# The last layer's shared experts right behind each batch's norm, the routed experts from the dealing out on, the gathers beside the last attention units

## The diff under test

The row of expert steps is cut in parts with starts and rates of their own. Layer 3's shared units of batch b start 10 quarters behind that batch's `READY3` (40 for the last batch), at 2.0 steps a quarter; its routed units start 74 quarters behind `READY3[3]`, at 1.9 steps. By the code's arithmetic the shared units of batches 0 to 2 fall in quarters 226 to 274, those of batch 3 in 335 to 351, the routed units in 369 to 473. The gathers follow 4 quarters later in both layers, 0.95 a quarter; layer 3's end at about quarter 517 of 568. `READY3` is now computed: (208, 225, 242, 295) for (208, 231, 255, 295). The shared weights are loaded at layer 2's unit 50, the routed ones two pieces a quarter instead of one. Features of all batches use one PSUM bank, and two of the four value parts of batches 1 and 2 move by a quarter.

```diff
-    READY3 = (208, 231, 255, 295)
-    FEATURES3 = (2, 2, 3, 4)
+    FEATURES3 = (2, 2, 2, 2)
...
-    def expert_steps(lx):
+    def expert_steps(lx, part):
         nsh, G, ni = len(shared[lx]), groups[lx], items[lx]
-        steps = [[("hidden", 0)], [("gated", 0)]]
-        for i in range(ni):
+        first, end = ((0, ni), ((0, nsh), (nsh, ni))[part])[lx]
+        steps = [[("rows", r)] for r in (0, 2) if first]
+        steps += [[("turned", first + u)] for u in range(2) if first]
+        steps += [[("hidden", first)], [("gated", first)]]
+        for i in range(first, end):
...
+    def gather_steps(lx):
+        pairs = 16 * topk[lx]
+        return [([("combine", i - 6)] if i >= 6 else []) + ([("gather", i)] if i < pairs else []) for i in range(pairs + 6)]
+
+    def spread(layer, steps, at, rate, earliest=lambda task: 0):
+        credit = 0.0
+        for tasks in steps:
+            while credit < 1.0 or at <= max([earliest(t) for t in tasks], default=0):
+                credit = min(credit + rate, 1.0 + rate)
+                at += 1
+            credit -= 1.0
+            plan[layer].setdefault(divmod(at - 1, 4), []).extend(tasks)
+        return at
...
-    plan = {2: spread(expert_steps(0), 17, 2.3), 3: spread(expert_steps(1), 27, 2.25)}
+    last = spread(2, expert_steps(0, 0), 68, 2.3)
+    assert spread(2, gather_steps(0), last + 4, 0.95) <= 4 * STEPS
+    added = [max(4 * n + i for (n, i), tasks in plan[2].items() for t in tasks if t[0] == "combine" and t[1] // 16 == b) for b in range(4)]
+    READY3 = [max(added[b], 4 * (16 * b + 25) + 2, 4 * (48 + LAG) - 9) + 1 for b in range(4)]
...
+    def earliest(task):
+        if task[0] != "hidden" or task[1] >= len(shared[1]):
+            return 0
+        b = task[1] // 8
+        return READY3[b] + (10 if b < 3 else 40) - 4 * LEAD
+
+    spread(3, expert_steps(1, 0), READY3[0] + 18 - 4 * LEAD, 2.0, earliest)
+    last = spread(3, expert_steps(1, 1), READY3[3] + 74 - 4 * LEAD, 1.9)
+    assert spread(3, gather_steps(1), last + 4, 0.95) <= 4 * STEPS
...
     def both(step, expert_step, beside_step, early_step):
...
+                for layer, m in ((2, n), (3, n - LEAD)):
+                    for task in plan[layer].get((m, i), ()):
+                        expert_step(layer - 2, task)
...
+                if layer == 2 and n == 50:
+                    shared3()
+            at_ = 4 * n + i - ROUTE_LATE[layer] - LOAD_FROM
+            for piece in range(at_, at_ + 1) if lx == 0 else range(2 * at_, 2 * at_ + 2):
+                weights(lx, piece)
```

More of the change, by code:

```diff
@@ L283, in build @@
     LAG, STEPS, LEAD = 6, 64 + 8 + 6, 64
-    READY3 = (208, 231, 255, 295)
-    FEATURES3 = (2, 2, 3, 4)
-    SPLIT3 = READY3[0] + 16
+    FEATURES3 = (2, 2, 2, 2)
     def early3():
@@ L339, in beside @@
                 for i in range(4):
-                    slot(16 * (b - 1) + lag + (0, 0, 1, 1)[i], (3, 3, 0, 0)[i], "values", b, i)
+                    late = b < 3 and i > 1
+                    slot(16 * (b - 1) + lag + late, 0 if late else 3, "values", b, i)
         return todo
@@ L357, in group @@
         return (layer, g) if g >= 0 else (layer - 1, g + 16)
-    early = early3()
     prep_steps = {0: 5, 2: 4, 3: 4}
@@ L373, in expert_steps @@
             r = G * (i - nsh + 4)
-            steps.append(([("rows", r)] if r >= 0 and r % 2 == 0 and r < ntiles[lx] else []) + [("hturned", i)])
-            steps.append([("hidden", i + 1)] if i + 1 < ni else [])
-            steps.append(([("gated", i + 1)] if i + 1 < ni else []) + ([("turned", i + 2)] if nsh <= i + 2 < ni else []))
+            fetch = [("rows", r)] if end > nsh and r >= 0 and r % 2 == 0 and r < ntiles[lx] else []
+            steps.append([("hturned", i)])
+            steps.append(fetch + ([("hidden", i + 1)] if i + 1 < end else []))
@@ L377, in expert_steps @@
+            steps.append(([("gated", i + 1)] if i + 1 < end else []) + ([("turned", i + 2)] if nsh <= i + 2 < end else []))
             steps.append([("down", i)])
-        steps += [[] for _ in range(10)]
+        return steps
+    def gather_steps(lx):
         pairs = 16 * topk[lx]
[L380 to L395, removed]
-    plan = {2: spread(expert_steps(0), 17, 2.3), 3: spread(expert_steps(1), 27, 2.25)}
@@ L398, in build @@
-    assert not plan[2][1]
+        return [([("combine", i - 6)] if i >= 6 else []) + ([("gather", i)] if i < pairs else []) for i in range(pairs + 6)]
[8 more added lines that the diff above has]
+        return at
@@ new lines, in build @@
+    plan = {2: {}, 3: {}}
+    last = spread(2, expert_steps(0, 0), 68, 2.3)
+    assert spread(2, gather_steps(0), last + 4, 0.95) <= 4 * STEPS
+    added = [max(4 * n + i for (n, i), tasks in plan[2].items() for t in tasks if t[0] == "combine" and t[1] // 16 == b) for b in range(4)]
+    READY3 = [max(added[b], 4 * (16 * b + 25) + 2, 4 * (48 + LAG) - 9) + 1 for b in range(4)]
+    SPLIT3 = READY3[0] + 16
+    early = early3()
+    def earliest(task):
[3 more added lines that the diff above has]
+        return READY3[b] + (10 if b < 3 else 40) - 4 * LEAD
@@ L401, in build, with both @@
+    spread(3, expert_steps(1, 0), READY3[0] + 18 - 4 * LEAD, 2.0, earliest)
+    last = spread(3, expert_steps(1, 1), READY3[3] + 74 - 4 * LEAD, 1.9)
+    assert spread(3, gather_steps(1), last + 4, 0.95) <= 4 * STEPS
     LOGITS, ROUTE_FROM, GATE_AT, EXP_AT, RANK_AT, RANK_DONE, SCATTER_FROM, LOAD_FROM = (0, 2), 3, 4, 18, 24, 26, 30, 45
     ROUTE_LATE = {2: 0, 3: READY3[3] + 8 - 4 * LEAD}
-    def both(step, beside_step, early_step, rest):
+    def both(step, expert_step, beside_step, early_step):
@@ L414, in both @@
                     early_step(*task)
-        for task in plan[3][1]:
-            rest(1, task)
     between = {}
@@ L791, in expert_step @@
                     n, wgu, f, down, be = shared[lx][i]
+                    if lx:
+                        wait_xt(3, n // 4)
                     ins = mm(bank[bk][:, 0:2 * f], XT[:, 128 * n:128 * n + 128], wgu, True, lx == 0)
@@ L835, in expert_step @@
                 i = task[1]
-                bk = 3 + i % 2
                 G, f = (1, shared[lx][i][2]) if i < nsh else (G, f)
@@ L839, in expert_step @@
                 nc_ = f // m
+                bk = 3 + i % 2
                 claim(bk)
@@ L882, in step @@
                 ranks(lx, layer)
-            for task in plan[layer][0].get((n, i), ()):
-                expert_step(lx, task)
         def beside_step(layer, n, i):
@@ L980, in pe_program @@
             prep2(0, i)
-        both(step, beside_step, early3, expert_step)
+        both(step, expert_step, beside_step, early3)
     def dve_program(dve):
@@ L1306, in expert_step @@
                 v = bank[bk][:, 0:2 * f * G].rearrange("p (g c k) -> p g c k", g=G, c=2)
-                hb = HB[:, i % 2, 0:f * G].rearrange("p (g k) -> p g k", g=G)
+                hb, gate, up = HB[:, i % 2, 0:f * G].rearrange("p (g k) -> p g k", g=G), v[:, :, 0, :], v[:, :, 1, :]
                 dve.wait_ge(TANH, lx, i)
-                e.scalar_tensor_tensor(out=hb, in0=hb, scalar=1.0, in1=v[:, :, 0, :], op0=ALU.add, op1=ALU.mult).then_inc(*GATED.up())
+                e.scalar_tensor_tensor(out=hb, in0=hb, scalar=1.0, in1=gate, op0=ALU.add, op1=ALU.mult).then_inc(*GATED.up())
                 dve.wait_last(GATED)
-                e.tensor_tensor(hb, hb, v[:, :, 1, :], ALU.mult).then_inc(*GATED.up(lx, i))
+                e.tensor_tensor(hb, hb, up, ALU.mult).then_inc(*GATED.up(lx, i))
             elif name == "down":
@@ L1318, in expert_step @@
                     x_last(n)
-                    dve.wait_ge(ROUTE, "done", lx)
+                    if lx == 0:
+                        dve.wait_ge(ROUTE, "done", 0)
                     e.scalar_tensor_tensor(out=X[:, n, :], in0=o[:, 0:128], scalar=0.5 if lx else SG[:, n:n + 1], in1=X[:, n, :],
@@ L1761, in expert_step @@
                 bk = 3 + i % 2
+                act.wait_ge(HID, lx, i)
                 G, f = (1, shared[lx][i][2]) if i < nsh else (G, f)
-                v = bank[bk][:, 0:2 * f * G].rearrange("p (g c k) -> p g c k", g=G, c=2)
-                act.wait_ge(HID, lx, i)
                 if i >= 2:
                     act.wait_ge(HTURN, lx, i - 2)
+                v = bank[bk][:, 0:2 * f * G].rearrange("p (g c k) -> p g c k", g=G, c=2)
                 e.activation(HB[:, i % 2, 0:f * G].rearrange("p (g k) -> p g k", g=G), v[:, :, 0, :], ACT.Tanh, scale=0.5).then_inc(*TANH.up(lx, i))
@@ L2009, in step @@
                 scatter(layer - 2, at_)
-            for task in plan[layer][0].get((n, i), ()):
-                expert_step(layer - 2, task)
         def beside_step(layer, n, i):
@@ L2113, in step @@
                     bias_parts()
-            weights(lx, 4 * n + i - ROUTE_LATE[layer] - LOAD_FROM)
-            for task in plan[layer][0].get((n, i), ()):
-                expert_step(lx, task)
+                if layer == 2 and n == 50:
[3 more added lines that the diff above has]
```

(14 more changed lines are left out.)

## The computation

```python
xn = layernorm(x)                      # layer 3
x = x + attention(xn) + moe(xn)        # both read xn, so they can run side by side

def moe(xf):                           # 2048 tokens x 128
    topi = top_2(xf @ Wg)              # 16 experts
    gates = softmax(where(mask(topi), xf @ Wg, -inf))
    for e in range(16):                # H = 256; only the chosen ones are computed by the kernel
        y += ((silu(xf @ W1[e] + b1[e]) * (xf @ W11[e] + b11[e])) @ W2[e] + b2[e]) * gates[:, e]
    z = silu(xf @ Ws1 + bs1) * (xf @ Ws11 + bs11) @ Ws2 + bs2    # shared, width 512
    return y + z
```

## The kernel as it stood

| what | before |
|---|---|
| median of 3 runs | 1892.79 us |
| profiled execution, its own time | 1892.57 us |
| its span | 1890.7 us |
| TensorE busy | 1388.2 us (73%) |
| VectorE busy | 1310.1 us (69%) |
| ScalarE busy | 956.3 us (51%) |
| GpSimd busy | 298.9 us (16%) |
| chain that ended last | PE 47%, DVE 34%, issue 8%, ACT 6% |

### Its profile

One profiled execution on the slowest core, in us unless ns is written; L12 is line 12 of the kernel. 1 busy time (PEld: TensorE's weight loads), 2 busy tenths in 40 slices (PEclk: granted clock), 3 DMA queues, 4 the chain that ended last, 5 costly groups with the idle time before them and its releaser, 6 DMA issues.

```text
span 1890.7 us, 22512 instructions
## 1 busy us (share of the span) xinstructions
PE 1388.2 (73%) x6401; PEld 618.0 (33%) x6402; DVE 1310.1 (69%) x4037; ACT 956.3 (51%) x2225; POOL 298.9 (16%) x388
## 2 busy tenths in 40 slices
PE   6888888875134421346889898878897899999984
PEld 2444444442011210121245555222232334444431
DVE  5988979997898986659466666667666555555552
ACT  2988978973444434202355455444544444444452
POOL 0201111020000000015550010444106110000024
PEclk7989989998555555555699999877878898999995
DMA  3010102001400000021513223223113601111111
GB/s 112 16 65 1 68 1 72 1 1 34 183 1 1 1 1 0 11 86 33 167 43 92 86 82 99 78 50 68 39 33 93 160 23 28 35 48 45 43 32 53
DMA packets 151441, 98.44 MB, mean 52 GB/s; under 512 B 73328, under 2 KB 136117, under 8 KB 151265
## 3 DMA queue, kind: packets, MB, share of 16 engines
q1 hardware_dynamic: 143543, 84.01, 15.0%
q0 software_dynamic: 6144, 12.60, 2.4%
q10 hardware_dynamic: 1632, 0.39, 0.1%
HBM read 60.83 MB, written 35.73 MB: 51 GB/s over the span
## 4 chain that ended last, share of the span: by engine, by line
PE 47%; DVE 34%; issue 8%; ACT 6%; another core or an unknown queue 2%; DMA 1%; SPq 1%; DVEq 0%; ACTq 0%
PE PS L483 40%; DVE RA L1593 5%; DVE nmx L1346 5%; PE PS L479 4%; DVE RA L1595 4%; DVE RA L1150 4%; DVE RA L1153 3%; PE PS L831 2%; DVE RB L1153 1%; DVE RB L1150 1%; PE PS L820 1%; DVE RA L1309 1%; DVE RA L1311 1%; ACT RA L1737 1%
## 5 line engine op out<-in xcount | busy, mean ns | idle before, releaser
L483 PE MATMUL PS<-RA 72*128 72x512 bf16 (+2 forms) x1360 | 464.8, 432 | 105.0 <-DVE nmx L1346 54.8
L1346 DVE TENSOR_REDUCE nmx<-PS 128x1 f32<-128x512 f32 x512 | 347.9, 685 | 195.9 <-PE PS L483 168.1
L1791 ACT ACTIVATE RA<-PS 128x512 f32<-128x512 f32 x512 | 302.2, 598 | 296.9 <-PE PS L483 235.5
L483 PEld LDWEIGHTS PS<-RA 72*128 72x128 bf16 (+3 forms) x1360 | 119.6, 103 | 419.5 <-issue 207.3
L483 PE MATMUL PS<-RA,Vs 128*32 128x512 f32 x1240 | 222.2, 714 | 0.7 <-issue 0.7
L1919 ACT ACTIVATE RA<-RA 128x8 f32<-128x8 f32 x511 | 107.4, 210 | 167.9 <-DVE RA L1593 167.0
L479 PE MATMUL PS<-ident,RB 128*128 128x128 f32 (+1 forms) x329 | 63.2, 338 | 137.3 <-DVE RB L1525 123.1
L1971 POOL DMA_INDIRECT RA<-yd,RA x96 | 93.4, 973 | 418.1 <-DMA yd<-RA 271.0
L483 PE MATMUL PS<-RB,RA 128*128 (+2 forms) x672 | 151.5, 343 | 4.6 <-DVE RA L1326 4.6
L483 PE MATMUL PS<-RB 128*128 (+3 forms) x280 | 107.2, 518 | 44.9 <-ACT RB L1893 28.7
L1150 DVE TENSOR_SCALAR RA<-PS 128x1024 f32<-128x1024 f32 x96 | 116.9, 1218 | 22.7 <-PE PS L483 22.7
(11 more groups left out here) (299 smaller groups left out, 2016.2 us busy)
## 6 DMA issues: line engine op xcount, KB each, us to landing
RA<-scr SPq DMA_DIRECT2D x288, 96.0 KB
xd<-Otok SPq DMA_DIRECT2D x36, 256.0 KB, 3.2
RA<-xd SPq DMA_DIRECT2D x72, 128.0 KB, 2.2
scr<-parts SPq DMA_DIRECT2D x48, 128.0 KB
yd<-RB SPq DMA_DIRECT2D x48, 128.0 KB, 1.8
RB<-in_L_ffn_W SPq DMA_DIRECT2D x24, 256.0 KB
scr<-parts SPq DMA_DIRECT2D x64, 48.0 KB
yd<-RA SPq DMA_DIRECT2D x48, 64.0 KB, 1.5
```

The costliest lines, as they stand in the source:

```text
L483: return e.matmul(o, l, r, start=first, stop=last)
L1346: e.tensor_reduce(nmx[:, (g + lx) % 3, c:c + 1], bank[(6, 0)[i % 2]], AX.X, ALU.max, negate=True).then_inc(*ROWMAX.up(layer, n, i))
L1791: e.activation(chunk(layer, k, i), bank[(1, 5)[i % 2]], ACT.Exp).then_inc(*EXP.up(layer, k, i))
```

## Measured

The kernel now needs 0.72% more time.

The changed kernel took 1904.47 us (median of 15 runs, 1896.54 to 1920.46) against 1892.67 us before (15 runs beside them): a ratio of 1.0072, with a 95% interval of 1.0049 to 1.0094. It is slower, by a little, where a gain of 12 us was forecast.

A forecast was written before the change was run, and what follows sets the result against it. The prediction took TensorE's stream to set the pace where the change acts. Its terms +38, +9, -20, about -30 and -11 gave -14, with 3 us kept back -12: 1881 us, between 1858 and 1902 us.

The forecast's parts named there:

- the stretch of the routed units: From 1504 to 1750 us, all routed units at 1.9 instead of 2.25 steps a quarter, about 2.2 us a quarter: -20 us.
- the 3 us for new waits: An allowance of 3 us kept back from the summed gain of 14 us for waits the change might add.
- The early stretch: About 48 quarters around 1289 to 1354 us: 24 shared units add 50 us, a rising clock returns about 12: +38 us.
- way to the other side: Early stretch pays the full 50 us, emptied last quarters fall to 1.82 us, no gain at the end: about 1905 us.
- The 8 late shared units: 8 shared units moved into the quarters before routing ends, a stretch with idle TensorE time: +9 us.
- The emptied last quarters: The 37 quarters from 1750 to 1840 us lose their experts, at 1.41 to 1.82 us each instead of 90 us in all: about -30 us.
- The end: Last 51 us, with gathers and combines in them: waits of 9.3 and 8.6 us fall away only in part: -11 us.

## Review

### Why the prediction was wrong

**The main cause.** The change starts the routed units of the last layer about 50 quarters (of an attention unit) earlier, and their first gathered rows are fetched by SyncE behind 16 split stores and 16 weight loads of the same moment. TensorE stands still for 18.2 us at the first routed unit (15.3 us in a second profile), and eleven quarters take 45.1 us where they took 25.9 before. With those three fetches issued from ScalarE and nothing else changed, the kernel took 1876.53 us, against 1896.61 us for the change itself and 1889.07 us for the kernel before, timed side by side: the wait costs 20.1 us in these medians (18.7 us by the ratios), and without it the change gains 12.5 us (ratio 0.9923, interval 0.9890 to 0.9957).

**The step that failed: the stretch of the routed units, and the 3 us for new waits.** The prediction took this stretch as a change of density, -20 us from 1504 to 1750 us, and kept 3 us back for new waits. It asked what TensorE had to do there, not whether the rows it needs could be there. In place of the 3 us stands the wait of 18.2 us. The profile before held a warning: the new start, quarter 369, begins there at 1488.9 us, and SyncE, just done with the stores, is at weight loads and stack loads until 1506 us. Behind the wait the term held: quarters 380 to 473 take 207.2 us for 231.0, -23.8 us, and -17.6 us in the run with the fetches on ScalarE. The arithmetic was loose as well: 99 quarters at the 2.2 us it named are 218 us of 246, which is -28 us and not -20; and -14 and 3 make -11, not -12.

**The early stretch.** Forecast +38 us for 24 shared units in quarters 226 to 274, with a rising clock; measured +51.0 us, so this term was 13 us too small. The clock did rise, from 0.81 to 0.89. But the place was misread: the code holds the units until quarter 256. In a run that only moved their start to quarter 227, the stretch cost +39.7 us. So the size of the term was right for another kernel than the one that ran. The prediction's way to the other side, that the early stretch keeps its low clock and pays 50 us, had the price of this stretch nearly right and the reason wrong; its time of about 1905 us is near the measured one by luck, since nothing in it is the wait, and the end, where it expected no gain, got shorter. By its own terms (50 + 9 - 20 - 23) it comes to about 1909 us.

**The 8 late shared units.** Forecast +9 us, measured +2.7 us for quarters 316 to 369 as a whole, and +4.3 to +11.3 us in three other profiles with the same work there: one profile does not tell this term from its forecast.

**The emptied last quarters.** Forecast -30 us, measured -31.7 us (52.8 us for 84.5).

**The end.** Forecast -11 us, as the first of the two long waits of ScalarE in the old end (9.3 and 8.6 us) was not plainly the gathers'. Measured -25.7 us: with the gathers gone from it, neither wait is in the last stretch, and its matmuls run at clock 0.84 for 0.57. When the routed units were moved 16 quarters back, so that half of the gathers lay behind the last maximum again, the stretch was back at 51.0 us and clock 0.50, with waits of 4.53 and 3.04 us of the same kind, and the kernel took 1896.33 us, although its wait for rows had shrunk to 4.6 us. This bears out that the end depends on where the gathers lie; what released the two waits was not tried by itself.

**Where luck comes in.** Without the wait the change gains 12.5 us, next to the 12 us forecast. That is no proof of the other terms: in the profile of that run the early stretch costs +53.0 us, 15 us more than forecast, and the end gives -25.7 us, 15 us more than forecast, and the two errors cancel.

**What stays open.** In the profiles the change gains 7.6 us of span, in timed runs it lost 11.8 us (and 7.5 us, not clear of zero, when timed again). The mean granted clock was taken in every execution and goes with its time: the profiled execution of the changed kernel had 0.809, the 16 others of the first timing 0.791 to 0.801. Whether the lower clock made them longer, or a longer wait lowered their mean clock, no trace here shows. Taking the wait away is worth 14.0 us between the two profiles and 20.1 us in the timed medians, so the wait may be longer in timed runs, which is not shown either.

The Trainium skill, page "DMA: Bandwidth & Descriptors", section "Issuing engines are not separate DMA queues", says that starting DMAs from several engines at once only saves the time a sequencer needs to start them, "which is usually small relative to the DMA itself". Here that time was not small: 26.2 us of SyncE for 16 stores of 48 KB. And more than that time was saved. Of TensorE's 18.2 us about 4.0 us are the last of these stores, 3.3 us SyncE's own wait for stores to land, 4.5 us six stack loads, and 6.4 us the fetch itself, 128 KB, which lands 2.3 us after its issue in the median of the whole kernel. Issued from ScalarE at 1545.80 us, it had none of the first three ahead of it.

### What to carry to other kernels

When work is started earlier, ask of each of its inputs who issues the transfer and what stands ahead of it on that engine; the engine that issues it can be full at the new place, and while TensorE waited here the other engines ran out of work too: from 1550 to 1560 us none was busy. Check the slots that a scheduling function really gives out before pricing them: here a lower bound of zero moved 24 units by about 29 quarters and made their stretch 11.3 us longer, of which 6.1 us were left one stretch later. And give the gathers that close a kernel other work to lie beside: with all 32 of them behind the last maximum the end took 25.7 us longer here, in waits and at a lower clock.

### What the runs showed of the hardware

The wait costs its length, and the low clock behind it little more. In the changed kernel the granted clock is 0.50 from 1550 to 1570 us and 0.58 from 1570 to 1580 us, before it is back at 1.00. Yet the eleven quarters take 18.1 us less where the wait was taken away (27.0 us for 45.1), as much as the wait of 18.2 us, and their 89 matmuls are busy for 25.42 us there and 25.49 us here.

The same instructions are not paced alike from one execution to the next. Up to quarter 369 the kernel with the later routed start runs the same program on TensorE as the changed kernel, yet from the first maximum to there it took 745.6 us for 727.3. In quarters 316 to 369 the same 356 matmuls were busy for 94.08 us at clock 0.75 in the one and for 85.50 us at clock 0.84 in the other. One profile can thus stand 18 us from another with no change in the work, as much as the effects in question; stretches with a wait of their own, cut at the same quarters, were the safer reading.

Time and clock go together over the executions of one kernel: of the changed kernel's 17 first ones the shortest (1884.88 us) had the highest mean granted clock, 0.809, and the longest (1920.46 us) the lowest, 0.791.
